# A fused convolution and attention kernel: attention steps and depthwise steps placed on other ticks

## The chip, the cores and the metric

One core of one Trainium2 chip runs the whole program. The metric is the device time of one execution in microseconds, the median of three. Engines are called PE (TensorE, the matrix engine), DVE (VectorE), ACT (ScalarE), POOL (GpSimd) and SP (SyncE, which here only issues transfers).

## The reference, cut to what matters

The input has 32 images of 96 channels and 56 x 56 pixels. Each image goes through two layers, and the batch is normalised at the end:

```
h   = relu(bn(w1 @ x))                       # 96 -> 576 channels
h   = relu(bn(dwconv3x3(h)))                 # 9 taps for each channel
x   = x + bn(w2 @ h)                         # 576 -> 96
mag = abs(rfft2(x)); ca = sigmoid(mlp(pools(convs(mag))))
sa  = sigmoid(convs(mean(x), l2(x), resize(mean(mag))))   # a 56 x 56 map
y   = x * ca * sa
aux = concat(y, coord, resize(mean(abs(rfft2(y)))))
offset, gate, y_base = conv3x3(aux)          # 18 + 50 + 96 output channels
y_def = sum over 9 taps of wd[tap] @ bilinear(y, p + offset[tap])
z   = (1 - gate) * y_base + gate * y_def
out = relu(batchnorm(z over all 32 images) + x)
```

## The kernel before, in words

**The pipeline.** `run` calls `iteration` once for each image, and each iteration is cut into 75 ticks (`TICKS`). An iteration works on three images at once: it samples one (bilinear interpolation and the deformable product), takes the next through the attention stage, and expands the one after that (the 96 to 576 convolution, depthwise taps, projection). Every engine has its own copy of `iteration` and walks the same tick lists in the same order, so nothing is chosen at run time: an engine that waits for a semaphore holds all that its list has behind it.

**Sampling** is the metronome. In each tick POOL issues three indirect gathers (L616), DVE makes six interpolation instructions (`lerp`, L1296: three of 192 elements, three of 96), PE makes three transposes (`turn_samples`, L818), and ACT moves them out of PSUM (L1046). Every third tick PE makes the nine taps of a tile (`taps`, L826), one tick later DVE mixes them with the gate (`mix`, L1304), and one tick after that PE turns the result (`turn_z`, L831). PE handles in tick t the samples that DVE interpolated in tick t - 2. So neither of the two can run more than about two ticks ahead of the other.

**Expansion.** `expand_schedule` spreads the 144 depthwise instructions of an image (`depthwise`, L1164; 18 units of eight taps, the ninth being made by ACT in `first_tap`, L919) over the ticks. It takes a list `other` that says how much DVE work besides depthwise each tick holds, and gives a tick as many depthwise instructions as are left of a common level. `PRODUCTS` then puts the `unit` products (L650 to L653), the first taps, the ReLUs (`relu_unit`, L925) and the two `project` products of each quarter (L664, ten matmul instructions, evacuated by ACT at L879 and added to `xb` by DVE one tick later, `residual`, L1174) at fixed distances from them. All these products go through one PSUM bank, `l0_bank`. `START` is the tick of the iteration in which an image's expansion begins.

**Attention.** `attend_schedule` is a hand-written list of (tick, step). `AHEAD` says how many ticks before the start of an iteration the list begins; tick 22 of the list is tick 14 of the iteration. DVE runs its part of each step one tick later than PE and ACT (`DVE_LAG`). The steps in their order: a Fourier transform of the image (`rows0`, `cols0`), sums and small convolutions that end in the map `sa` (`logits` on DVE, L1208 and L1211; `excite` and `spatial` on ACT, L1007 and L1010; then SP writes the map to memory and reads it back to all partitions, L540 and L542); `scale`, seven DVE instructions (L1221) that make y from x, ca and the map; a Fourier transform of y (`rows1`: L686, L694; `cols1`: L705, L713, with the DVE sum L1187); the corner table (`corners`, 26 steps: PE L796, ACT L1024, and for each pair of them the DVE differences L1233 and L1236, after which SP stores the pair, L561; ACT may refill a pair's buffer once its store has landed); `root1`, `energy1`, `resize1` (the spectrum's mean, gathered by SP through the tile `fek`, L534, and sent through memory into a row of `aux`, L548 and L550); `conv`, 25 steps of nine matmuls (L806), which read that row; and `rows_and_weights`, four DVE pieces that turn the offsets into gather rows and weights and apply the gate. Piece 3 begins by waiting for a sigmoid of ACT (L1038), which itself waits for piece 2. Rows, columns, corners, sums and conv all take turns on two PSUM banks.

Within one tick DVE does: interpolations and depthwise steps in turn, the mix, the statistics, the residual additions, and then the attention steps. PE does: transposes, taps, the turn of z, the products, the attention steps. Within one tick the attention steps stand in the order in which `attend_schedule` puts them, so a `corners` step comes ahead of `energy1` or `resize1` of the same tick. SP walks the same list: for a pair of corners it waits for the second difference of that pair, and what it has to issue for later steps stands behind that wait.

The names and lines that the change touches or that the prediction speaks of: `AHEAD`, `START`, `attend_schedule`, `expand_schedule`; in the engine blocks `product`, `first_tap`, `relu_unit`, `residual`, `attend` and `rows_and_weights`.

Of the kernel before, what the change touches and what calls it, by code (L numbers as in the profile page):

```python
# [34 lines left out]
NT = (H * ST57 + P - 1) // P  # L35
FLAT = NT * P
SHIFT = (0, ST57, 1, ST57 + 1)
GT = -(-(58 * ST57 + 1) // P)
# [93 lines left out]
DVE_LAG = 1  # L132
# [4 lines left out]
TICKS = N_TH  # L137
TAPS1 = TAPS - 1


AHEAD = 8
START = 60
MIDDLE = 28


def attend_schedule():


    out = []

    def put(name, count, first, per_tick=1.0):
        for j in range(count):
            out.append((int(first + j / per_tick), name, j))

    put("rows0", 8, 0, 1.5)
    put("cols0", 9, 5, 1.5)
    put("means", N_MEANS, 11)
    put("sums", N_MEANS, 12)
    for tick, name in ((10, "squares"), (12, "root0"), (13, "energy0"), (14, "pooled"), (16, "resize"), (17, "along_h"), (18, "along_w"),
                       (19, "conv3"), (20, "squeeze"), (20, "logits"), (21, "excite"), (21, "spatial")):  # L160
        put(name, 1, tick)
    put("scale", 7, 22, 1.2)
    put("rows1", 8, 28, 1.4)
    put("cols1", 9, 33, 1.4)
    put("corners", GT, 29, 2.4)
    put("root1", 1, 40)
    put("energy1", 1, 42)
    put("resize1", 1, 43)
    put("conv", NT, 45, 1.05)
    put("rows_and_weights", 4, 69)  # L170
    return sorted(out, key=lambda x: x[0])


ATTEND = attend_schedule()


def attending(tick, at, old):


    return (at, tick + AHEAD) if tick + AHEAD < TICKS else (old, tick + AHEAD - TICKS)  # L180

# [9 lines left out]
def expanding(tick, new, old):  # L191


    return (old, tick + TICKS - START) if tick < START else (new, tick - START)

# [9 lines left out]
def chunks(h):  # L205
    return 4 if UNITS[h][1] == KT - 1 else 2


def expand_schedule():

    other = [1.8] * TICKS
    for t, name, _ in ATTEND:
        other[(t - AHEAD + DVE_LAG) % TICKS] += {"rows_and_weights": 2.5, "corners": 0.4, "scale": 1.5, "cols0": 0.25, "cols1": 0.25, "pooled": 3.0}.get(name, 0)
    weight = [1.0] * (N_U * TAPS1)
    first, end = 2, TICKS - 6
    steps, products = [], []
    span = [(START + age) % TICKS for age in range(first, end)]  # L220
    level = (sum(weight) + sum(other[t] for t in span)) / len(span)
    room = [max(level - other[t], 0.3) for t in span]
    scale = sum(weight) / sum(room)
    t, left = 0, room[0] * scale
    for w in weight:
        while left < w / 2 and t < len(span) - 1:
            t += 1
            left += room[t] * scale
        steps.append(first + t)
        left -= w  # L230
    for h in range(N_U):
        first = steps[TAPS1 * h]
        for c in range(chunks(h)):
            products.append((max(first - 2 - chunks(h) + c, 0) if h else c // 2, "unit", h, c))
        products.append((max(first - 2, 1), "tap", h, 0))
        products.append((steps[TAPS1 * h + TAPS1 - 1] + 1, "relu", h, 0))
    for q in range(4):
        for c in range(2):
            products.append((steps[TAPS1 * LAST_OF[q] + TAPS1 - 1] + 2 + c, "project", q, c))
    return steps, sorted(products, key=lambda x: x[0])  # L240


DW_TICK, PRODUCTS = expand_schedule()
assert PRODUCTS[-1][0] + DVE_LAG < TICKS and ATTEND[-1][0] + DVE_LAG < TICKS
N_DW = len(DW_TICK)
# [31 lines left out]
def build(nc, d, out):  # L277
# [7 lines left out]
    with ExitStack() as ctx:  # L285
# [200 lines left out]
        def _(sp):  # L486
# [9 lines left out]
            def iteration(new, old, at, sa, last):  # L496
                for tick in range(TICKS):
# [11 lines left out]
                    if im is not None:  # L509
                        for st, name, j in ATTEND:  # L510
# [40 lines left out]
                            if name == "corners" and (j % CT == CT - 1 or j == GT - 1):  # L551
# [4 lines left out]
                                if g == 0:  # L556
# [5 lines left out]
                                             cort[:, k, 0:nt, :, :].rearrange("p t a c -> p t (a c)")).then_inc(s_cor[k], 16)  # L562
                    if tick == START - 1 and old is not None:

# [957 lines left out]
```

How the kernel before makes its waits and increments, by code:

```python
def wait(eng, sem, value):  # L109
    if isinstance(value, int) and value <= 0:
        return
    eng.wait_ge(sem, value)
# [371 lines left out]
        @block.sync  # L485
        def _(sp):
            sp.dma_start(xb[:, 0, :], d["x"][0]).then_inc(s_x, 16)
            for dst, src in loads:
                sp.dma_start(dst, src).then_inc(s_const, 16)
            sp.wait_ge(s_zeroed, 1)
            sp.dma_start(aux[C:AUXC, 0:AUXW], d["planes"]).then_inc(s_coord, 16)
            sp.wait_ge(s_x, 16)
            sp.dma_start(xb[:, 1, :], d["x"][1]).then_inc(s_x, 16)
            def iteration(new, old, at, sa, last):
                for tick in range(TICKS):
                    im, n = sampling(tick, LAG_TURN + 1, sa, last)
                    t, rest = divmod(n, 3)
                    if im is not None and rest == 0 and (t % 4 == 3 or t == NT - 1):
                        q = t // 4
                        w = min(ZCH, FLAT - q * ZCH)
                        sp.wait_ge(s_zev, im.at(NT, t + 1))
                        k = im.slot(NZ, q, 2)
                        sp.sem_inc(s_sturn, 1)
                        sp.dma_start(z_d[im.at(1)][:, q * ZCH:q * ZCH + w], zc[:, k, 0:w]).then_inc(s_zst[k], 16)
# [5 lines left out]
                            if name == "scale" and j == 6 and new is not None:  # L513
                                sp.wait_ge(s_y, im.at(7, 7))
                                sp.sem_inc(s_sturn, 1)
                                sp.wait_ge(s_x1st, im.at(16, 16))
                                sp.sem_inc(s_sturn, 1)
```

## Time and profile before

| | us |
|---|---|
| median of three executions | 12418.48 (12406.26 to 12425.34) |
| the profiled execution's own time | 12418.93 |
| its span, first to last instruction | 12416.8 |
| DVE busy | 10395.7 (84%) |
| PE matmul busy | 10033.4 (81%), mean granted clock 0.808 |
| POOL busy | 8003.4 (64%) |
| ACT busy | 5401.4 (44%) |
| the chain that ended last, share of the span | PE 43%, DVE 29%, issue 13%, DMA 7%, ACT 5% |
| first and last interpolation (L1296) starts | 559.8 and 12007.6 |

How to read it: no engine is busy all the time, and the chain that ended last changes between PE and DVE. The digits of the 40 slices are almost the same from slice 3 to slice 37 (DVE 7 to 9, PE 8), because each of the 32 images passes through the same 75 ticks. The normalisation pass over all images fills the last 400 us or so, and the filling of the pipeline the first 560 us. So one image's 75 ticks, some 360 us, are what has to be read.

### The profile page before, as it was taken

To read this page: it belongs to the slowest core of one execution; us is meant where nothing else is said; L and a number is where in the kernel's file an instruction comes from. 1 tells how busy PE (TensorE), PEld (TensorE's weight loads), DVE (VectorE), ACT (ScalarE), POOL (GpSimd) and SP (SyncE) were. 2 spreads that over 40 slices of the span, in tenths; PEclk is the share of its full clock that TensorE was granted. 3 is DMA by queue.
4 is the path that set the end of the run, shared out by engine and by line. 5 is a ranking of instruction groups with operands and counts; after the bars stand their busy time and mean duration, and the time that the engine had idled before them with its cause. 6 is when DMAs were issued, how large, how long until landed. Compare 5 with 4: busy or idle time off the path is not lost.

```text
span 12416.8 us, 203677 instructions
## 1 busy us (share of the span) xinstructions
PE 10033.4 (81%) x60102; PEld 7927.5 (64%) x60102; DVE 10395.7 (84%) x23311; ACT 5401.4 (44%) x10441; POOL 8003.4 (64%) x7204
## 2 busy tenths in 40 slices
PE   5888888888888888888888888888888888888740
PEld 2576666667666666766666676666677666667630
DVE  7788988988898898889889888988988898897642
ACT  3444444444444444444444444444444444444212
POOL 0166676766777676666767666666766677676750
PEclk7788878888887888888787988878888888888755
DMA  0255555555555555555555555555555555555569
GB/s 20 60 152 155 152 154 150 150 146 153 155 153 154 149 149 146 150 155 151 156 149 148 146 154 154 150 153 147 150 147 152 153 151 155 147 146 157 172 191 293
DMA packets 642169, 1869.67 MB, mean 151 GB/s; under 512 B 148071, under 2 KB 258159, under 8 KB 622582
## 3 DMA queue, kind: packets, MB, share of 16 engines
q0 software_dynamic: 460800, 1416.04, 40.4%
q1 hardware_dynamic: 180220, 439.85, 11.5%
q8 instruction: 533, 8.73, 0.3%
q14 instruction: 616, 5.05, 0.1%
HBM read 1573.36 MB, written 280.77 MB: 149 GB/s over the span
## 4 chain that ended last, share of the span: by engine, by line
PE 43%; DVE 29%; issue 13%; DMA 7%; ACT 5%; POOL 2%; SPq 1%; DVEq 0%; ACTq 0%; POOLq 0%
PE bank L806 17%; DVE gbuf L1296 13%; DVE sums L1164 8%; PE bank L826 7%; PE bank L664 6%; PE bank L818 3%; DMA xb<-x_scratch 2%; PE bank L694 2%; DMA abuf<-sa_scratch 2%; PE bank L653 2%; POOL gbuf L616 2%; PE bank L796 1%; PE bank L651 1%; PE bank L686 1%; PE bank L713 1%
## 5 line engine op out<-in xcount | busy, mean ns | idle before, releaser
L616 POOL DMA_INDIRECT gbuf<-corner_scratch,rowi x7200 | 8003.2, 1112 | 4000.1 <-issue 1979.4
L1296 DVE SCALAR_TENSOR_TENSOR gbuf<-gbuf,wts 128x192 f32<-128x192 f32 (+1 forms) x14400 | 4415.4, 361 | 294.6 <-DMA gbuf<-corner_scratch,rowi 245.0
L1164 DVE SCALAR_TENSOR_TENSOR sums<-hbuf,wdw,sums 128x784 f32<-128x784 f32 x3072 | 3171.7, 1032 | 24.6
L826 PE MATMUL bank<-wd,samp 97*128 97x96 f32 x14400 | 2206.1, 321 | 0.6 <-ACT zc L1057 0.6
L806 PE MATMUL bank<-wc,aux 102*128 102x164 f32 x14400 | 2190.1, 308 | 5.8 <-DMA aux<-freq_scratch 5.8
L806 PEld LDWEIGHTS bank<-wc,aux 102*128 102x128 f32 x14400 | 2089.7, 194 | 144.0 <-issue 77.2
L826 PEld LDWEIGHTS bank<-wd,samp 97*128 97x128 f32 x14400 | 2158.8, 238 | 15.9 <-issue 12.6
L1046 ACT ACTIVATE samp<-bank 96x384 f32<-96x384 f32 x2400 | 1162.8, 484 | 1792.5 <-PE bank L818 1780.1
L818 PE MATMUL bank<-ident,gbuf 128*96 128x128 f32 x7200 | 1476.8, 323 | 264.5 <-ACT samp L1046 134.3
L818 PEld LDWEIGHTS bank<-ident,gbuf 128*96 128x96 f32 x7200 | 964.4, 149 | 723.9 <-issue 485.5
L892 ACT ACTIVATE hbuf<-bank,scb 128x448 f32<-128x448 f32 (+1 forms) x1024 | 729.8, 713 | 992.4 <-PE bank L653 574.6
L664 PE MATMUL bank<-dwo,w2t 128*96 128x392 f32 (+1 forms) x2560 | 1021.0, 540 | 138.8 <-ACT hbuf L892 118.3
L653 PE MATMUL bank<-xb,w1t 96*128 96x448 f32 (+1 forms) x1728 | 1017.7, 678 | 110.0 <-ACT hbuf L892 81.7
L831 PE MATMUL bank<-ident,zt 128*96 128x128 f32 x800 | 268.8, 336 | 879.4 <-DVE zt L1304 863.3
L664 PEld LDWEIGHTS bank<-dwo,w2t 128*96 128x96 f32 (+1 forms) x2560 | 407.8, 174 | 693.9 <-issue 524.1
L831 PEld LDWEIGHTS bank<-ident,zt 128*96 128x96 f32 x800 | 110.5, 138 | 995.5 <-DVE zt L1304 977.3
L925 ACT ACTIVATE dwo<-dwo,scb 128x784 f32<-128x784 f32 x576 | 598.3, 1039 | 187.6 <-DVE dwo L1164 163.2
L694 PE MATMUL bank<-dftw,turned 113*96 113x116 f32 (+1 forms) x3584 | 561.9, 312 | 20.5 <-ACT abuf L947 11.7
L879 ACT ACTIVATE w2o<-bank,scb 96x392 f32<-96x392 f32 x256 | 172.8, 675 | 914.7 <-PE bank L664 914.7
L796 PE MATMUL bank<-ident,aux 96*128 96x96 f32 x3328 | 443.9, 267 | 136.0 <-ACT turned L956 44.5
L1174 DVE TENSOR_TENSOR xb<-w2o,xb 96x392 f32<-96x392 f32 x256 | 144.7, 565 | 475.8 <-ACT w2o L879 475.8
L1164 DVE SCALAR_TENSOR_TENSOR sums<-hbuf,wdw,dwo 128x784 f32<-128x784 f32 x512 | 526.0, 1027 | 17.0 <-ACT dwo L919 13.8
(149 smaller groups left out, 10701.2 us busy)
## 6 DMA issues: line engine op xcount, KB each, us to landing
corner_scratch<-cort SPq DMA_DIRECT2D x416, 384.0 KB
gbuf<-corner_scratch,rowi POOLq DMA_INDIRECT x7200
gbuf<-z_scratch SPq DMA_DIRECT2D x32, 1200.0 KB, 12.8
xb<-in_x SPq DMA_DIRECT2D x32, 1176.0 KB, 7.7
x_scratch<-xb SPq DMA_DIRECT2D x32, 1176.0 KB, 5.9
abuf<-sa_scratch SPq DMA_DIRECT2D x32, 1176.0 KB
xb<-x_scratch SPq DMA_DIRECT2D x32, 1176.0 KB, 16.4
out<-dwo SPq DMA_DIRECT2D x32, 1176.0 KB, 8.1
```

The lines of the kernel that those rows point to most:

```text
L616: pool.indirect_dma_start(out=gbuf[:, k, 4 * a:4 * a + 4, :].rearrange("p a c -> p (a c)"), out_offset=None, in_=corner_d[sa.par], in_offs ...
L653: mm = pe.matmul(bank[:, 0:rows * W], w1, xb[:, ex.par, r * W:(r + rows) * W], start=True, stop=True)
L664: mm = pe.matmul(bank[0:C, 0:CH * W], lhs, rhs, start=(k == 0), stop=(k == KT - 1))
L694: mm = pe.matmul(bank[0:C, a * 2 * FQ1:(a + 1) * 2 * FQ1], turned[0:112 + f, j % 2, a, :], dftw57[:, :] if f else dftw[:, :], start=True, ...
L806: mm = pe.matmul(bank[:, a * CO:(a + 1) * CO], aux[:, q:q + P], wc[:, tap, :], start=(tap == 0), stop=(tap == TAPS - 1))
L818: mm = pe.transpose(bank[0:C, a * P:(a + 1) * P], gbuf[:, k, 4 * a, :], ident[:, :])
L826: mm = pe.matmul(y_bank[:, 0:C], samp[:, k, tap, :], wd[:, tap, :], start=(tap == 0), stop=(tap == TAPS - 1))
L892: act.activation(padded(u)[:, r - top:r - top + rows, 1:57], l0_bank[:, 0:rows * W].rearrange("p (r w) -> p r w", w=W), ACT.Relu, scale=sc ...
L925: act.activation(dwtile(q, k), dwtile(q, k), ACT.Relu, scale=scb[:, 2, k:k + 1], bias=scb[:, 3, k:k + 1]).then_inc(s_relu, 1)
L1046: act.activation(samp[0:C, sa.slot(NT, t, 2), 3 * th:3 * th + 3, :].rearrange("p a q -> p (a q)"), s_bank[0:C, 0:3 * P], ACT.Copy).then_in ...
L1164: dve.scalar_tensor_tensor(out=ends if tap == TAPS1 - 1 else acc, in0=hb[:, dy:dy + QUART, dx:dx + W], scalar=wdw[:, k, tap + 1:tap + 2], ...
L1296: ins = dve.scalar_tensor_tensor(out=to, in0=step, scalar=wts[:, sa.par, t, THIRD * th + a, axis:axis + 1], in1=to, op0=ALU.mult, op1=ALU.add)
```

## The change

It moves steps to other ticks and adds or removes no instruction. The whole attention list begins two ticks earlier (`AHEAD` 10 for 8), as does the expansion (`START` 58 for 60). `scale`, `rows1`, `cols1` and what follows get new ticks in the list, so that in ticks of the iteration: `spatial` moves from 13 to 11 while `scale` stays at 14 to 18 (14 to 19 before); `rows1` begins at 19 (20); `corners` runs from 20 to 35 (21 to 31), 1.65 a tick instead of 2.4; `energy1` is at 32 (34) and `resize1` at 34 (35); `conv` runs from 36 to 60 (37 to 59), one a tick; the four pieces of `rows_and_weights` are at 61, 62, 63 and 63 (61, 62, 63 and 64). The list `other` gets other weights, and with it the depthwise steps and products move.

```
-AHEAD = 8
-START = 60
+AHEAD = 10
+START = 58
...
-    put("scale", 7, 22, 1.2)
-    put("rows1", 8, 28, 1.4)
-    put("cols1", 9, 33, 1.4)
-    put("corners", GT, 29, 2.4)
-    put("root1", 1, 40)
+    put("scale", 7, 24, 1.4)
+    put("rows1", 8, 29, 1.4)
+    put("cols1", 9, 34, 1.4)
+    put("corners", GT, 30, 1.65)
+    put("root1", 1, 41)
     put("energy1", 1, 42)
-    put("resize1", 1, 43)
-    put("conv", NT, 45, 1.05)
-    put("rows_and_weights", 4, 69)
+    put("resize1", 1, 44)
+    put("conv", NT, 46, 0.97)
+    for j, tick in enumerate((71, 72, 73, 73)):
+        out.append((tick, "rows_and_weights", j))
...
-    other = [1.8] * TICKS
+    other = [2.05] * TICKS
     for t, name, _ in ATTEND:
-        other[(t - AHEAD + DVE_LAG) % TICKS] += {"rows_and_weights": 2.5, "corners": 0.4, "scale": 1.5, "cols0": 0.25, "cols1": 0.25, "pooled": 3.0}.get(name, 0)
+        other[(t - AHEAD + DVE_LAG) % TICKS] += {"rows_and_weights": 2.6, "corners": 0.55, "scale": 0.7, "cols0": 0.36, "cols1": 0.36, "pooled": 4.0, "logits": 0.7}.get(name, 0)
```

Both lists are computed when the program is built. Evaluated with the old and the new constants they give these depthwise steps for each tick of the iteration:

| ticks | before | after |
|---|---|---|
| 0 to 9 | 2 2 3 2 3 2 3 0 3 3 | 2 2 3 3 2 0 3 3 2 3 |
| 10 to 19 | 2 3 3 3 2 1 1 1 1 1 | 3 2 2 3 3 1 2 1 2 2 |
| 20 to 29 | 2 2 2 2 1 2 2 1 1 1 | 3 2 1 2 2 1 2 1 1 2 |
| 30 to 39 | 2 2 1 3 3 2 3 3 3 2 | 1 1 2 2 2 2 2 3 2 3 |
| 40 to 49 | 3 3 2 3 3 2 3 3 3 2 | 3 2 3 3 2 3 3 2 3 3 |
| 50 to 59 | 3 3 2 3 0 0 0 0 0 0 | 2 3 0 0 0 0 0 0 0 0 |
| 60 to 69 | 0 0 0 1 0 0 3 3 2 3 | 3 2 1 0 0 3 3 2 3 3 |
| 70 to 74 | 3 2 3 2 3 | 2 2 3 2 2 |

The `project` products of the four quarters, before: ticks 8, 9, 24, 25, 43, 44, 55, 56; after: 5, 6, 20, 21, 41, 42, 53, 54. The first tap of the next image's first unit is made by ACT in tick 61 before and 59 after, so that DVE can begin its depthwise steps in tick 63 before and 60 after.

## Rows read from the trace of the kernel before

**Rows 1.** Who DVE waited for, whole run: us in total, times, longest us
```profile
DVE xb L1174 <- ACT w2o L879: 475.8, 168, 9.2
DVE zt L1304 <- PE bank L826: 286.3, 86, 6.7
...
DVE cort L1233 <- ACT cort L1024: 230.0, 144, 4.2
DVE mag L1187 <- ACT sqb L965: 159.5, 82, 4.4
DVE aux L1221 <- DMA abuf<-sa_scratch: 142.5, 31, 6.5
```

**Rows 2.** Timeline around the map: start us, us, engine, line, [idle before <- releaser]
```profile
5334.37 0.34 ACT L1010 ACTIVATE samap<-qmap,svec 56x56 f32<-56x56 f32 x1 [3.03 <-DVE qmap L1211]
...
5345.49 1.28 DVE L1221 SCALAR_TENSOR_TENSOR aux<-xb,vecs,abuf 96x448 f32<-96x448 f32 x2 [4.98 <-DMA abuf<-sa_scratch]
```

**Rows 3.** Timeline, two DVE ticks of three depthwise steps begin
```profile
5319.35 1.07 DVE L1296 SCALAR_TENSOR_TENSOR gbuf<-gbuf,wts 128x192 f32<-128x192 f32 x3
...
5323.98 1.07 DVE L1296 SCALAR_TENSOR_TENSOR gbuf<-gbuf,wts 128x192 f32<-128x192 f32 x3
```

**Rows 4.** Who DVE waited for, one image, 5365 to 5421 us
```profile
DVE cort L1233 <- ACT cort L1024: 5.3, 4, 2.4
DVE mag L1187 <- ACT sqb L965: 4.3, 2, 3.3
DVE xb L1174 <- ACT w2o L879: 3.3, 2, 2.2
```

**Rows 5.** Timeline of PE in the corner stretch, ticks 20 to 26
```profile
5364.93 1.83 PE L686 MATMUL bank<-ident,aux 96*113 96x96 f32 x8 [2.81 <-DVE aux L1221]
...
5368.30 0.85 PE L818 MATMUL bank<-ident,gbuf 128*96 128x128 f32 x3
...
5387.21 3.69 PE L664 MATMUL bank<-dwo,w2t 128*96 128x392 f32 x10 [0.89 <-ACT hbuf L892]
...
5390.83 0.64 PE L686 MATMUL bank<-ident,aux 96*113 96x96 f32 x4
...
5393.29 0.49 PE L818 MATMUL bank<-ident,gbuf 128*96 128x128 f32 x3
...
5398.99 1.03 PE L694 MATMUL bank<-dftw,turned 113*96 113x116 f32 x8
...
5403.95 0.49 PE L818 MATMUL bank<-ident,gbuf 128*96 128x128 f32 x3
```

**Rows 6.** The start of the conv stretch: us, busy (x count) of PE, PEld, DVE, ACT, POOL, PE clock, DMA
```profile
5447.00:5457.00 10.00, 9.93 (x39) 8.63 (x40) 9.93 (x22) 4.36 (x7) 6.43 (x7) 0.50 0.47 126
```

**Rows 7.** The project products of that image: ns min/median/max, first and last start
```profile
L664 PE MATMUL bank<-dwo,w2t x80: 489/492/962, 5302.7 to 5547.0; 128*96 128x392 f32 x64, 64*96 64x392 f32 x16
```

**Rows 8.** Timeline of SP and PE around resize1
```profile
5441.75 2.82 SPq L534 DMA_DIRECT2D fek<-abuf  x4
...
5447.07 0.40 PE L761 MATMUL bank<-resz,fek 29*56 29x56 f32 x2 [0.58 <-DMA fek<-abuf]
```

**Rows 9.** Timeline of PE, one conv tick: its first instruction and the next tick's
```profile
5477.51 0.49 PE L818 MATMUL bank<-ident,gbuf 128*96 128x128 f32 x3
...
5483.01 0.49 PE L818 MATMUL bank<-ident,gbuf 128*96 128x128 f32 x3
```

**Rows 10.** Timeline at both ends of the conv stretch
```profile
5447.41 0.87 PE L818 MATMUL bank<-ident,gbuf 128*96 128x128 f32 x3
...
5565.73 0.32 DVE L1304 SCALAR_TENSOR_TENSOR zt<-bank,gate,ybase 128x96 f32<-128x96 f32 x1 [6.37 <-PE bank L826]
...
5568.05 0.49 PE L818 MATMUL bank<-ident,gbuf 128*96 128x128 f32 x3
...
5569.20 0.94 ACT L919 ACTIVATE dwo<-hbuf,wdw 128x784 f32<-128x784 f32 x1
```

**Rows 11.** Timeline, the gate's sigmoid
```profile
5580.18 0.32 ACT L1038 ACTIVATE gate<-gatem,dg2b 128x25 f32<-128x25 f32 x1 [3.88 <-DVE gatem L1276]
```

## The prediction

> **What bounds the kernel now.** I read three views in this order. First, who DVE waited for over the whole run [rows 1]: five waits sum to 1294 us, or 40.4 us for each of 32 images. An image takes 357.7 us by the starts of the first and last interpolation in the table above ((12007.6 - 559.8)/32, the last images being shorter), so the rest, more than 315 us, is DVE's own work. The work is the same after the change; only the waits can move. Second, the timeline of one image, where the waits stand in three places. DVE waits 5.0 us at `scale` for the map to come back from memory [rows 2]; in the mean 4.5 (142.5/32) [rows 1]. It waits 12.9 us in the stretch where the second transform, the corner table and two `project` products fall together [rows 4], 16 in the mean as worked out below. What is left of the 40.4, some 19 or 20, lies nearly all in the conv stretch, where PE makes products and taps late; the last of these waits is 6.4 us [rows 10]. Elsewhere DVE is bound: a tick with three depthwise steps takes 4.63 us [rows 3], which I read as six interpolations, 1.62, and three steps of 1.0. Third, PE's clock: it is at half speed, 1.2 GHz, in the first 10 us of the conv stretch [rows 6], and a matmul of `project` takes 0.49 us at full speed and up to 0.96 at half [rows 7].
>
> The sum is made against the profiled execution's own 12418.9 us; the median shown, 12418.5, is the same for this purpose. A measurement of this kernel can tell 0.2%, 25 us, from no change.
>
> **The change, part by part, for one image.**
>
> *Map wait, -4.5.* The sigmoid begins at 5334.4 and `scale` at 5345.5, 11.1 us later, of which 5.0 is idle [rows 2]. After, three ticks (2, 3 and 3 depthwise steps: 3.7, 4.8, 4.6) and most of a fourth, 3.3 us, lie between: 16.4 us. The wait goes, with 5 us to spare. What hides the round trip is depthwise work that the new weights put there; if two of its steps were missing, the wait would still be gone. Bounds: 3.5, if the transfers are slower for starting beside other traffic, and 4.5.
>
> *Corner stretch, -2.9.* Count from the moment when DVE has ended the last `scale`, and ask for each DVE tick how much later its input comes than DVE's own work would reach it; the largest such lag is what the stretch costs. After, it is largest at corners 6 and 7, DVE tick 25. DVE's work up to there: six ticks of sampling at 1.62, 9.7; eleven depthwise steps at 0.99, 10.9; two residual additions, 1.1; three earlier pairs of corners, 3.3; two mixes, 0.5: 25.5 us. PE's: the first two row steps 3.4 (5364.93 to 5368.30); five sets of transposes and two turns 2.8; taps twice, 4.0; `project` twice, 7.4 (3.69 each); the row steps and corners of ticks 20 to 23, 11.1 (one row step with two corners is 2.46, 5390.83 to 5393.29); the last row step, the first column steps and one corner, 4.5 (4.96 with two corners, 5398.99 to 5403.95); one unit, 1.9 [rows 5]. That is 35.1, and 0.4 for the evacuation: 35.5. The lag is 10.0 us. That holds for the clock of the image shown. Its waits at L1233 and L1187 are 9.6 us [rows 4] against 12.2 in the mean (389.5/32) [rows 1]; with an estimate of 0.6 for L1174 the mean image pays 3.2 more, 16.1 in all, which I put down to full speed coming later. The same 3.2 makes 13.2 of 10.0: 2.9 less than before. The stretch does not get free because the two `project` products, in ticks 24 and 25 before, now fall in 20 and 21, ahead of nearly all corners. Bounds: no slow clock at all, a lag of 10.0 and a gain of 6; both products at half speed, twice 3.6 more on 10.0 and some for the rows, a loss of 2.
>
> Here the Trainium skill has a rule that speaks against this weight on the clock: "TensorE: Matmul & The Clock Gate", Part 1, tells to leave the ramp penalty out of a model since it is under 1% of a typical span. In this trace the 10 us at half speed [rows 6] cost some 5 us of 358 in the conv stretch alone, over 1%, so the sum keeps the clock's share; left out, the corner stretch would give 6 instead of 2.9.
>
> *Conv stretch, +4.9.* From PE's tick 36 to its tick 61 are 120.6 us (5447.41 to 5568.05) [rows 10], and PE has no idle time in them that matters. The content stays, but for one half unit, -0.7. Before, DVE's last wait ends 118.3 us in (5565.73) [rows 10], at the mix of tick 61. After, DVE has depthwise steps in tick 60, and they wait for ACT's first tap of tick 59. A conv tick with taps and half a unit takes 5.50 (5477.51 to 5483.01) [rows 9]: 0.33 for the transposes, 2.0 taps, 0.7 unit, 2.5 conv. So ticks 59 (with a turn) and 60 (with taps) are 2.9 and 4.9, and PE's tick 59 begins at 120.6 - 0.7 - 7.8 = 112.1. The first tap ended 2.1 us after its tick's transposes before (5568.05, and 5569.20 + 0.94) [rows 10]; with the evacuation of a turn in between, 2.3: at 114.4. So DVE is let go 3.9 us earlier than before. But its own work up to there is shorter by 8.4: 42 depthwise steps instead of 49, 7.0; a tick of sampling with a mix less and what else lies in it, 2.5; one pair of corners more, -1.1. That makes 4.5 us more waiting. And the start of the stretch: SP reaches `energy1` only behind its wait for corners 20 and 21, which DVE ends with tick 33. Then comes that store, 0.4, and from the first transfer of `fek` to the product 5.3 us (5441.75 to 5447.07) [rows 8]. DVE needs 4.8 for tick 34 (two steps, a pair of corners), so `resize1` starts 0.9 us into DVE's tick 35, and 2.4 later, behind transposes, a turn and corner 25, PE begins tick 36, 0.3 us ahead of DVE's; before it was 0.7 ahead. Queued behind that product are PE's ticks 35 and 36 with their taps, which DVE's mix of tick 37 awaits with 5 us to spare. Together 4.5 + 0.4 = 4.9. Bounds: +2.5 if SP's order cost nothing and the first tap came at once; +6.5 if the half clock at the start lasts 3 us longer.
>
> *Gate, +0.4.* Pieces 2 and 3 stand in one DVE tick, so DVE now waits for the sigmoid between them: 0.32 and the way there and back [rows 11]. The table load ahead of it is done while ACT waits. ACT now holds its queue one tick longer; PE's next transposes wait with it, and the mix of tick 67 has over 5 us to spare. Bounds 0 and 1.
>
> *The rest, 0.* The first transform, the pooled sums, the load of x and the store of x1 move as a block. POOL's gathers are busy for 3.3 us a tick (8003.4/2400, from the table), and after the change no tick in which DVE is bound falls under 3.6. Filling and the last pass keep their content, 10 us either way.
>
> **Sum.** -4.5 - 2.9 + 4.9 + 0.4 = -2.1 us an image, times 31 images: -65 us. 12418.9 - 65 = 12354.
>
> **Rivals.** *The corner stretch pays off in full* (0.20): full speed comes before `project`, as in the image shown, and stays. Then the lag is 10.0, the stretch gives 6.1 and an image -5.3: 12255. For it: the stretch now begins with dense work. Against it: the mean over the images is 3.2 above the shown one. This is also where the skill's rule on the ramp leads. *Slower, the products collide at half clock* (0.20): both `project` products are made while PE is still at 1.2 GHz, in ticks 20 and 21, right after the ticks of `scale` in which PE has little to do. Twice 3.6 more and a slow first set of rows put the lag at corners 6 and 7 to some 18.2, so an image costs 2.1 + 4.9 + 0.4 - 4.5 = +2.9: 12509. It decides from 2.9 us of extra PE time over the forecast on, which is when an image becomes 0.8 us slower. For it: a matmul of `project` did take 0.96 us once [rows 7]. *The map is late all the same* (0.04), because `logits` or the sigmoid wait for PE: the 4.5 come back, 12493. The forecast (0.56) has its own range of 12295 to 12420.
>
> **How the numbers follow.** The forecast's own range is -4.0 to 0 us an image: its terms are known to 1 or 2 us each and do not all err one way. Of its 0.56, 0.41 is faster than 12394 and 0.15 within 25 us. The first rival adds 0.17 to faster and 0.03 to within 0.2% (its gain may be met by a longer half clock later); the other two are slower. That gives 0.58, 0.18 and 0.24. The range reaches from the first rival's centre, 12255, to 12470, which leaves out half of that rival and a little over half of the slower ones.
>
> **What would show it.** Right: no wait of L1221 for the map; waits of L1233 and L1187 lower than 389.5 us together, with those of L1174 ahead of them in the stretch; a new wait of L1164 for ACT's L919 of 5 us or more an image in place of L1304's last one; one wait of some 0.5 us for L1038; SP's `fek` transfers right behind a corner store. Wrong: L1221 still waiting; a clock that is full when the row steps begin; or DVE's tick 60 without a wait.

## The result and the profile after

The changed kernel takes 12319.84 us, median of four runs (12315.95 to 12328.07); the kernel before took 12412.37 beside it (four runs, 12403.3 to 12425.34). The ratio is 0.9927, its 95% interval 0.9913 to 0.9941: 93 us less by the medians, where 65 were forecast. The profiled execution has a span of 12317.5 us against 12416.8, with the same mean clock (0.809 and 0.808) and nearly the same busy time of DVE (10378.9 and 10395.7 us).

First the view with which the prediction began, who DVE waited for over the whole run (us in total, times, longest us). Lines behind 166 have numbers one higher than before.

```profile
DVE xb L1175 <- ACT w2o L880: 407.1, 151, 10.3
DVE gbuf L1297 <- DMA gbuf<-corner_scratch,rowi: 348.3, 218, 5.7
...
DVE cort L1234 <- ACT cort L1025: 264.8, 102, 3.5
DVE zt L1305 <- PE bank L827: 182.8, 96, 3.7
DVE sums L1165 <- ACT dwo L920: 176.4, 32, 12.7
DVE mag L1188 <- ACT sqb L966: 88.9, 61, 5.3
...
DVE gatem L1281 <- ACT gate L1039: 13.6, 32, 0.5
```

Against [rows 1]: the wait for the map is gone, 142.5 us. L1234 and L1188 have 353.7 together where their lines had 389.5. There are two new waits, 5.5 us an image for the first tap and 0.4 for the gate's sigmoid. The waits for PE's taps (L1305) lost 103.5 us. The second line is POOL's gathers, 245.0 us before:

```profile
DVE gbuf L1296 <- DMA gbuf<-corner_scratch,rowi: 245.0, 162, 7.4
```

In the 20 images of the table below this wait grows from 0.5 to 3.5 us an image, at ticks 54, 58 and 60; most of what is left of both sums stands in the last three images. At those places DVE has no depthwise step to do, and three gathers of some 0.95 us, with 0.30 between them, take POOL 3.8 us a tick where the six interpolations take DVE 1.9:

```profile
5497.92 1.88 DVE L1297 SCALAR_TENSOR_TENSOR gbuf<-gbuf,wts 128x192 f32<-128x192 f32 x6
5498.06 1.08 POOL L617 DMA_INDIRECT gbuf<-corner_scratch,rowi  x1 [0.30 <-issue]
5499.45 0.94 POOL L617 DMA_INDIRECT gbuf<-corner_scratch,rowi  x1 [0.30 <-issue]
...
5501.17 1.07 DVE L1297 SCALAR_TENSOR_TENSOR gbuf<-gbuf,wts 128x192 f32<-128x192 f32 x3 [1.37 <-DMA gbuf<-corner_scratch,rowi]
```

The prediction had compared the gathers only with the ticks in which DVE is bound.

The map's round trip is now covered. These three lines of the timeline (start, duration) are the sigmoid, the read back and the first `scale`, 15.6 us after the sigmoid where 16.4 were worked out, with no idle time in brackets:

```profile
5275.90 0.34 ACT L1011 ACTIVATE samap<-qmap,svec 56x56 f32<-56x56 f32 x1
...
5278.28 0.31 SPq L543 DMA_DIRECT2D abuf<-sa_scratch  x1
...
5291.45 1.27 DVE L1222 SCALAR_TENSOR_TENSOR aux<-xb,vecs,abuf 96x448 f32<-96x448 f32 x2
```

A place that the prediction did not have is PE's ticks 32 to 36. PE's timeline (in brackets the idle time before, and what ended it):

```profile
5373.35 0.58 PE L819 MATMUL bank<-ident,gbuf 128*96 128x128 f32 x3 [3.17 <-ACT samp L1047]
...
5380.04 1.72 PE L731 MATMUL bank<-mag,ones 96*32 96x448 f32 x8 [2.39 <-ACT cort L1025]
...
5382.36 3.99 PE L827 MATMUL bank<-wd,samp 97*128 97x96 f32 x18
...
5392.54 0.27 PE L762 MATMUL bank<-resz,fek 29*56 29x56 f32 x2 [1.32 <-ACT cort L1025]
...
5394.44 4.00 PE L827 MATMUL bank<-wd,samp 97*128 97x96 f32 x18
...
5400.02 4.81 PE L807 MATMUL bank<-wc,aux 102*128 102x164 f32 x18
5404.66 0.49 PE L819 MATMUL bank<-ident,gbuf 128*96 128x128 f32 x3
5404.99 0.82 PE L654 MATMUL bank<-xb,w1t 96*128 96x392 f32 x2
5405.66 2.67 PE L807 MATMUL bank<-wc,aux 102*128 102x164 f32 x18
```

PE idles twice in tick 32, and then nine taps take 3.99 us in tick 33 and 4.00 in tick 36, and the first convolution 4.81; the second one takes 2.67. The windows of those two stretches show the clock (us, busy and count of PE, PEld, DVE, ACT, POOL, then PE's clock):

```profile
5381.00:5389.00 8.00, 8.00 (x39) 6.54 (x33) 4.64 (x11) 3.28 (x6) 2.84 (x3) 0.50 0.42 136
5394.00:5405.00 11.00, 11.00 (x47) 10.35 (x48) 10.93 (x26) 2.42 (x4) 7.27 (x7) 0.53 0.62 181
```

It is the lower level, 1.2 GHz. Ahead of the second stretch PE had idled for no more than 1.32 us and 0.23 us. DVE pays for it in tick 34, at the corners:

```profile
5386.39 0.32 DVE L1305 SCALAR_TENSOR_TENSOR zt<-bank,gate,ybase 128x96 f32<-128x96 f32 x1 [1.03 <-PE bank L827]
5389.76 0.56 DVE L1234 TENSOR_TENSOR cort<-cort 128x384 f32<-128x384 f32 x1 [3.05 <-ACT cort L1025]
```

**One image in the mean.** The table is worked out from the traces: for the images 8 to 27 I cut DVE's time at the first interpolation of each tick, and summed the idle time ahead of its instructions (over 0.06 us) by tick. "Image" is the mean time from one image's start to the next. The columns are DVE ticks. Each row is one execution: the one of e6 was the fastest of its five, 16 us under their median, and the one of e1 the slowest of its six, 16 us above, which is 0.5 us an image.

| kernel | image | 0-11 | 12-18 | 19-23 | 24-30 | 31-35 | 36-43 | 44-51 | 52-60 | 61-74 |
|---|---|---|---|---|---|---|---|---|---|---|
| before | 362.7 | 1.8 | 4.5 | 4.9 | 11.2 | 0 | 0 | 2.0 | 9.1 | 7.0 |
| after | 360.4 | 2.4 | 0 | 8.2 | 1.2 | 4.0 | 4.2 | 0 | 18.0 | 0.7 |
| e1 scale early | 361.6 | 2.7 | 3.2 | 5.9 | 1.2 | 4.0 | 4.0 | 0 | 18.0 | 1.3 |
| e3 weights alone | 362.2 | 1.5 | 2.9 | 9.3 | 6.6 | 0 | 0 | 4.2 | 8.5 | 7.0 |
| e4 corners dense | 359.5 | 2.7 | 0 | 7.6 | 6.1 | 0 | 2.1 | 0 | 17.9 | 0.6 |
| e7 project late | 360.3 | 3.2 | 0 | 3.0 | 5.8 | 4.1 | 3.6 | 0 | 18.1 | 0.8 |
| e5 conv dense | 367.4 | 2.2 | 0 | 8.1 | 1.2 | 4.1 | 6.5 | 0 | 20.7 | 3.2 |
| e6 gate single | 365.4 | 2.3 | 0 | 10.2 | 0.5 | 4.0 | 2.4 | 3.5 | 20.9 | 0.1 |
| e10 conv spread alone | 367.9 | 2.7 | 4.2 | 5.3 | 9.8 | 0 | 0 | 1.1 | 9.9 | 12.7 |
| e8 energy early | 355.6 | 2.9 | 0 | 8.1 | 1.3 | 1.8 | 1.7 | 0 | 18.1 | 0.6 |
| e11 energy early, corners dense | 358.5 | 2.1 | 0 | 7.6 | 6.3 | 0 | 1.4 | 0 | 18.1 | 0.7 |
| e9 depthwise in conv | 357.9 | 1.8 | 0.3 | 8.7 | 2.8 | 5.4 | 0 | 0 | 16.6 | 0.4 |
| e12 depthwise from 57 | 356.1 | 5.6 | 0 | 5.0 | 1.9 | 1.4 | 2.9 | 0 | 16.8 | 0.9 |

An image is 2.3 us shorter, 72 us in 31 images. The other 27 of the 99 us between the two profiled spans lie at both ends: the first interpolation starts 10.9 us earlier (548.9 for 559.8); the first four images take 1429.2 us for 1447.6, 9 more than four times 2.3; the three images that start 29th to 31st gain 21, 14 more than three times 2.3. The images between the fourth and the table's first gain 5 less than four times 2.3, and what stands behind the last three gives back 3.

### The profile page after: what moved, and what is told of

Same layout as the page of the kernel before. It is cut to its first block, busy times and chain, and to the rows that moved or that the text cites. A ratio compares the mean times of both kernels' runs of the same rounds, so it can differ in the third digit from the quotient of the medians.

```text
span 12317.5 us, 203677 instructions
## 1 busy us (share of the span) xinstructions
PE 9971.1 (81%) x60102; PEld 7983.4 (65%) x60102; DVE 10378.9 (84%) x23311; ACT 5364.5 (44%) x10441; POOL 8139.1 (66%) x7204
## 4 chain that ended last, share of the span: by engine, by line
PE 44%; DVE 32%; issue 13%; ACT 5%; DMA 4%; POOL 2%; DVEq 0%; SPq 0%; ACTq 0%; POOLq 0%
PE bank L807 16%; DVE gbuf L1297 14%; DVE sums L1165 8%; PE bank L827 8%; PE bank L665 6%; PE bank L819 3%; PE bank L654 3%; DMA xb<-x_scratch 2%; PE bank L695 2%; DVE dwo L1165 2%; POOL gbuf L617 2%; PE bank L652 1%; DVE aux L1222 1%; PE bank L797 1%; PE bank L714 1%
## 5 line engine op out<-in xcount | busy, mean ns | idle before, releaser
L617 POOL DMA_INDIRECT gbuf<-corner_scratch,rowi x7200 | 8138.9, 1130 | 3764.1 <-issue 2031.7
L1165 DVE SCALAR_TENSOR_TENSOR sums<-hbuf,wdw,sums 128x784 f32<-128x784 f32 x3072 | 3169.6, 1032 | 19.3
L807 PE MATMUL bank<-wc,aux 102*128 102x164 f32 x14400 | 2216.1, 310 | 3.4 <-DMA aux<-freq_scratch 3.4
L827 PEld LDWEIGHTS bank<-wd,samp 97*128 97x128 f32 x14400 | 2166.3, 239 | 16.4 <-issue 13.3
L665 PE MATMUL bank<-dwo,w2t 128*96 128x392 f32 (+1 forms) x2560 | 971.4, 518 | 96.7 <-ACT hbuf L893 73.8
L1165 DVE SCALAR_TENSOR_TENSOR sums<-hbuf,wdw,dwo 128x784 f32<-128x784 f32 x512 | 528.2, 1032 | 188.9 <-ACT dwo L920 176.4
L714 PE MATMUL bank<-dfth,turned 112*96 112x112 f32 x3712 | 484.9, 274 | 96.4 <-ACT turned L957 74.4
L797 PEld LDWEIGHTS bank<-ident,aux 96*128 96x128 f32 x3328 | 368.0, 156 | 288.6 <-ACT sqb L966 101.6
L695 PE MATMUL bank<-dftw,turned 113*96 113x116 f32 (+1 forms) x3584 | 532.4, 301 | 21.1 <-ACT abuf L948 14.4
## 6 DMA issues: line engine op xcount, KB each, us to landing
xb<-x_scratch SPq DMA_DIRECT2D x32, 1176.0 KB, 16.6
```

The costliest lines, as they stand in the source:

```text
L617: pool.indirect_dma_start(out=gbuf[:, k, 4 * a:4 * a + 4, :].rearrange("p a c -> p (a c)"), out_offset=None, in_=corner_d[sa.par], in_offs ...
L665: mm = pe.matmul(bank[0:C, 0:CH * W], lhs, rhs, start=(k == 0), stop=(k == KT - 1))
L695: mm = pe.matmul(bank[0:C, a * 2 * FQ1:(a + 1) * 2 * FQ1], turned[0:112 + f, j % 2, a, :], dftw57[:, :] if f else dftw[:, :], start=True, ...
L797: mm = pe.transpose(bank[:, a * C:(a + 1) * C], aux[0:C, q:q + P], ident[0:C, 0:C])
L807: mm = pe.matmul(bank[:, a * CO:(a + 1) * CO], aux[:, q:q + P], wc[:, tap, :], start=(tap == 0), stop=(tap == TAPS - 1))
L827: mm = pe.matmul(y_bank[:, 0:C], samp[:, k, tap, :], wd[:, tap, :], start=(tap == 0), stop=(tap == TAPS - 1))
```

## The experiments

All are compared by their ratio to the kernel before, run on the same chip; after is 0.9927. Most intervals reach 0.0013 to 0.0018 to either side (e5's 0.0024), so a difference of under some 0.002 between two ratios can't be told from none.

### The parts undone one by one

**Scale back behind the map.**
```
-    put("scale", 7, 24, 1.4)
+    put("scale", 7, 22, 1.4)
```


> The changed kernel, but `scale` begins one tick behind the map again (22 instead of 24; the depthwise steps are levelled anew around it). Theory: the two ticks (2 and 3 depthwise steps, some 8.5 us of DVE's work) were the cover of the map's round trip. Without them DVE has about 8 us of own work where the round trip wants 11.1, so the wait at `scale` comes back at 3 to 4.5 us an image, 100 to 145 us in the whole run, and nothing gives it back later, since PE and ACT wait for the scaled map too: 12320 + 120 = 12440. Rival: the corner stretch behind it gives the time back, as DVE then waits less for PE there: within 25 us of 12320, though the wait at `scale` is back.

Measured: 12356.15 us, ratio 0.9941 (0.9927 to 0.9954). Its waits of DVE:

```profile
DVE xb L1175 <- ACT w2o L880: 359.6, 122, 10.3
...
DVE cort L1234 <- ACT cort L1025: 225.0, 93, 3.8
...
DVE aux L1222 <- DMA abuf<-sa_scratch: 106.6, 32, 6.2
```

The wait comes back as worked out, 3.3 us an image, but L1175 and L1234 together give back 87.3 us of the 106.6. By the table an image is 1.2 us longer, not 3.2: ticks 19 to 23 wait 2.3 less. Even these 1.2 are not sure, as the ratio is only 0.0014 above that of after, some 0.6 us an image, and the two intervals overlap. My theory ("nothing gives it back later") fell. What DVE awaits there are in part products such as `project` (L1175), which do not hang on `scale`; I take it that a DVE that comes later therefore waits less.

**The weights undone, and the weights alone.**
```
-    other = [2.05] * TICKS
+    other = [1.8] * TICKS
```
The dictionary of weights goes back with it. In e3 it is the reverse edit, on the kernel before.

> The changed kernel's order of the attention stage with the old weights of the depthwise planner. Two more depthwise steps lie in ticks 26 to 35 and one in ticks 0 to 13, three fewer in ticks 14 to 18; the conv stretch keeps its 45. Theory: the new weights earn nothing; the three stretches wait as long as after the change, and steps that move from DVE-bound ticks into the corner stretch hide there: 12320 or up to 2 us an image less, 12260 to 12330. Rival: the levelling earns the gain, and without it the time is near that of before, over 12380.

> The kernel before with nothing but the new weights of the depthwise planner. Ticks 14 to 18 get five steps more, ticks 26 to 35 three fewer and the tick ahead of `scale` one fewer. Theory: the weights help only together with the new order. The wait for the map grows by 1 us an image, and the stretch with the corner table waits 1 to 3 us more because steps that stood in its waits now stand where DVE is bound: 12412 + 60 to 120, some 12500. Rival: the levelling by itself earns part of the gain: 12400 or less.

Measured: e2 12312.94, ratio 0.9914 (0.9901 to 0.9927); e3 12418.58, ratio 1.0002 (0.9989 to 1.0016). The weights earn nothing that could be told, in either order. For e3 I had forecast a loss and missed: the map's wait did not grow but shrank (4.5 to 2.9), the two `project` products moved to ticks 22 and 23, and the corner stretch waits as long in sum (15.9 for 16.1), only earlier. The depthwise steps moved along the stretch, and the sum of the waits stayed.

**The corner table dense again.**
```
-    put("corners", GT, 30, 1.65)
+    put("corners", GT, 30, 2.4)
```


> The changed kernel with the corner table at 2.4 a tick as before, from the same first tick; everything else stays. Theory (the two places of the corner stretch trade): the waits of DVE ticks 21 to 26 grow by 1 to 3 us an image, since more corners stand ahead of the row steps, and the new wait of DVE tick 34 (4.0 us an image) shrinks by 2 to 4, since the table is written four ticks earlier: 12320 within 40 us. Rival: the spread table is what earned the gain of the corner stretch, and all of it and more comes back: 12400 or over, with the wait of tick 34 unchanged.

Measured: 12316.03, ratio 0.9916 (0.9903 to 0.9929). As the theory had it: ticks 19 to 30 wait 13.7 instead of 9.4, tick 34 nothing instead of 4.0. Undone alone, the spread of the corner table takes nothing from the gain.

**The convolution dense again, and the gate's pieces with it.**
```
-    put("conv", NT, 46, 0.97)
+    put("conv", NT, 46, 1.05)
```
and in e6 also
```
-    for j, tick in enumerate((71, 72, 73, 73)):
+    for j, tick in enumerate((70, 71, 72, 73)):
```


> The changed kernel with the convolution at 1.05 a tick as before (23 ticks instead of 26), from the same first tick; the gate's pieces and everything else stay. Theory: PE is the bound of the conv stretch, so what counts is how much of it stands ahead of the first tap of the next image (tick 59). With 1.5 convolution steps of 2.5 us more ahead of it, DVE's new wait for ACT's first tap grows by 2.5 to 3.7 us an image, and the waits behind it shrink by about 1: 12320 + 60, within 12340 and 12430. Rival: only the sum of PE's work counts: within 25 us of 12320.

> As the kernel with the convolution at 1.05 a tick, and the gate's four pieces one to a tick again (70, 71, 72, 73). Theory: the wait for the sigmoid between pieces 2 and 3 (13.6 us in the whole run) goes, and nothing else: 13 us under the kernel with the convolution at 1.05. Rival: with piece 0 a tick earlier, DVE's 2.6 us a piece stand beside the three depthwise steps that wait for the first tap, which brings up to 2.5 us an image.

Measured: e5 12521.28, ratio 1.0085 (1.0062 to 1.0109), 201 us above after and slower than before; e6 12500.65, ratio 1.0059 (1.0043 to 1.0075). The place of e5's theory was right and its size, 60, far too small. The table has three parts: 2.3 us in tick 43 (two convolution steps now stand in tick 36, so one more of 2.7 us is ahead of the `project` products that DVE awaits), 2.7 in ticks 52 to 60, about as forecast in size (but only 1.2 of it at the first tap, and 1.8 at the mix of tick 58), and 2.5 in ticks 61 to 74, which I had thought would shrink. PE's timeline of e5 behind the last convolution shows the third:

```profile
5609.13 0.51 PE L819 MATMUL bank<-ident,gbuf 128*96 128x128 f32 x3
5614.12 0.45 PE L832 MATMUL bank<-ident,zt 128*96 128x128 f32 x1 [4.48 <-DVE zt L1305]
...
5616.31 4.00 PE L827 MATMUL bank<-wd,samp 97*128 97x96 f32 x18
```

and the same place in after, where the convolution of tick 60 stands:

```profile
5510.60 2.70 PE L807 MATMUL bank<-wc,aux 102*128 102x164 f32 x18
5513.14 0.49 PE L819 MATMUL bank<-ident,gbuf 128*96 128x128 f32 x3
...
5516.30 2.15 PE L827 MATMUL bank<-wd,samp 97*128 97x96 f32 x18
```

With the convolution done two ticks early, PE idles 4.5 us for DVE, which itself waits for the first tap, and the taps behind it are made at half clock. PE's mean clock in tick 64 is 0.50 for 0.74 in after, and DVE waits 2.65 us in tick 71 for PE's first transform. So I take it that the last convolutions serve twice: they fill PE's time while DVE waits for the first tap, and the taps behind them are made at full clock. In e6 the wait for the sigmoid is gone, 0.4 us an image or 13 us; the medians differ by 21, and with these intervals nothing more can be said.

**The projects four ticks later.**
```
-products.append((steps[TAPS1 * LAST_OF[q] + TAPS1 - 1] + 2 + c, "project", q, c))
+products.append((steps[TAPS1 * LAST_OF[q] + TAPS1 - 1] + 2 + c + 4 * (q == 1), "project", q, c))
```


> The changed kernel with the two `project` products of the second quarter four ticks later, in PE ticks 24 and 25, where they stood before; all else stays. Theory: the 8.0 us an image that DVE waits in ticks 21 and 22 are these two products (3.7 us each) ahead of the rows and corners; they go, and as much comes back in ticks 25 and 26. The clock then rises to full later than in PE tick 20, since the dense product is no longer there: in 21 to 23, as before. Together 12320 within 30 us. Rival 1: behind the first rows the products are hidden, and the gain is 3 us an image, 12230. Rival 2: full speed does not hang on these products; it still comes in tick 20.

Measured: 12337.73, ratio 0.9931 (0.9915 to 0.9948). The waits of ticks 19 to 23 fall from 8.2 to 3.0, and ticks 24 to 30 go from 1.2 to 5.8: the products cost the same in either place. PE's mean clock in tick 20 is 0.73 instead of 0.88, but full in tick 21 in both: full speed does not hang on them in this kernel (rival 2), though tick 20 is slower without them.

### One part of the change alone, on the kernel before

```
-    put("conv", NT, 45, 1.05)
-    put("rows_and_weights", 4, 69)
+    put("conv", NT, 45, 0.97)
+    for j, tick in enumerate((70, 71, 72, 72)):
+        out.append((tick, "rows_and_weights", j))
```


> The kernel before with the convolution at 0.97 a tick instead of 1.05, and the gate's pieces in 70, 71, 72 and 72; the map, the corner table, the weights and the two starts stay as before. Undone in the changed kernel, the spread cost 7.0 us an image, part of it by half clock in PE ticks 65 to 67 and a wait of 2.65 us in DVE's first transform. Theory: it does the same here, as the last wait of 6.5 us in tick 61 falls behind fewer convolution steps: 3 to 6 us an image less, 12275, within 12220 and 12330, which is all that the whole change gained or more. Rival: the spread only pays back what the depthwise start two ticks earlier costs, and is worth nothing without it: within 25 us of 12412.

Measured: 12539.79, ratio 1.0113 (1.0094 to 1.0131), and both theories miss. An image has 5.2 us more. DVE's waits of one image from tick 60 on are, in this kernel,

```profile
DVE sums L1165 <- ACT dwo L920: 5.7, 1, 5.7
DVE zt L1305 <- PE bank L827: 4.0, 1, 4.0
DVE mag L1188 <- ACT sqb L966: 2.5, 1, 2.5
```

where before had one of 6.4 [rows 10]. The planner now puts three depthwise steps in tick 62, and the tap they need is made in tick 61, from units that PE makes behind 23 of the 25 convolution steps. In after the tap is made two ticks earlier (`START` 58). So the spread convolution is worth 7.0 us an image in the changed kernel, and costs 5.2 in the one before: it has no price of its own. That the early first tap is what it needs beside it is my reading of the tick of the 5.7 us wait; the tap was not moved alone.

### The wait of tick 34, and a faster kernel

```
-    put("root1", 1, 41)
-    put("energy1", 1, 42)
-    put("resize1", 1, 44)
+    put("root1", 1, 40)
+    put("energy1", 1, 41)
+    put("resize1", 1, 43)
```


> The changed kernel with `root1`, `energy1` and `resize1` one tick earlier each (40, 41 and 43). Theory: DVE's wait in tick 34 (4.0 us an image), which I had not forecast, is the energy chain made at half clock, with ACT held by a table load and a square root between the corners; one tick earlier it overlaps the last column step, and the resizing product no longer stands right ahead of the convolution: 1 to 2 us an image less, 12280, within 12250 and 12305. Rival: PE is behind in that stretch whatever the order: within 15 us of 12320.

Measured: 12173.33 us (12157.85 to 12182.08), ratio 0.9794 (0.9778 to 0.9810), 147 us under after by the medians (165 by the ratios) where I had forecast 40. PE's timeline of e8 in the same ticks:

```profile
5300.87 1.72 PE L731 MATMUL bank<-mag,ones 96*32 96x448 f32 x8 [5.59 <-ACT mag L971]
...
5305.92 2.15 PE L827 MATMUL bank<-wd,samp 97*128 97x96 f32 x18
...
5315.50 2.15 PE L827 MATMUL bank<-wd,samp 97*128 97x96 f32 x18
...
5320.93 4.08 PE L807 MATMUL bank<-wc,aux 102*128 102x164 f32 x18 [2.37 <-DMA aux<-freq_scratch]
```

PE idles in one piece of 5.59 us in tick 31, is at half clock for a tick and a half, and is back at full for both sets of taps. In the mean of 20 images:

| | clock in PE ticks 31 to 36 | taps of 33 and 36, us | first convolution, us |
|---|---|---|---|
| after | 0.94 0.54 0.50 0.78 0.98 0.52 | 3.99, 3.99 | 4.76 |
| e8 | 0.73 0.56 1.00 0.67 0.50 0.89 | 2.15, 2.22 | 3.57 |
| e4 | 1.00 0.89 0.53 0.53 0.51 0.54 | 3.88, 4.01 | 4.39 |
| e11 | 0.74 0.51 0.97 1.00 0.87 0.54 | 2.20, 4.11 | 4.31 |

These matmuls get shorter by 1.84, 1.77 and 1.19 us. In all, the same 126 matmul instructions of ticks 31 to 36 keep PE busy for 21.6 us in e8 and for 28.8 in after, though PE idles 1.6 us more in e8. The image is 4.8 us shorter (360.4 to 355.6): 2.2 of it in tick 34's wait, 2.5 in tick 43's. I had taken the order of the chain for the cost; it was the clock in which the steps behind it fall. In e8 the clock falls a second time too, in ticks 34 and 35, but no taps and no convolution stand there. The Trainium skill ("TensorE: Matmul & The Clock Gate", Part 1) puts the ramp penalty at under 1% of a typical kernel's span, in a paragraph on the first matmuls of a kernel. Here the clock falls anew in every image, and the shift of one small chain under it is worth 4.8 us of 360, or 1.3%.

The three runs that follow try to add to e8.

**The corner table dense, on e8 (e11).**
```
-    put("corners", GT, 30, 1.65)
+    put("corners", GT, 30, 2.4)
```


> The kernel with the energy chain one tick earlier, and with the corner table at 2.4 a tick. The gain of the earlier chain came from the clock: with it the transposed taps of PE ticks 33 and 36 took 2.15 and 2.22 us instead of 3.99 each, and the first convolution 3.57 instead of 4.76. Theory: it needs the corners of ticks 31 to 35 to keep PE busy behind the energy products. With the table done by tick 30, PE is at half clock in ticks 33 to 36 as in the run with the dense table alone (0.53, 0.53, 0.51, 0.54), and the gain of 4.8 us an image is mostly lost: 12300, within 12270 and 12330. Rival: what counts is the place of the energy chain, and the two add up: 12150, within 12120 and 12180.

Measured: 12275.79, ratio 0.9904 (0.9887 to 0.9921), within the theory's 12300 ± 30. The mechanism is only half of it: in ticks 33 to 35 PE is at full clock, against what I wrote; but the taps of tick 36 and most of the first convolution are at half. PE is busy 2.1 us less in ticks 31 to 36 than in e4, and the gain over e4 is 0.9 us an image.

**More depthwise steps in the conv stretch, on e8 (e9).**
```
-    ... "pooled": 4.0, "logits": 0.7}.get(name, 0)
+    ... "pooled": 4.0, "logits": 0.7, "conv": -0.5}.get(name, 0)
```


> The kernel with the energy chain one tick earlier (12173 in its run), and in the depthwise planner a weight of -0.5 for each convolution step, which puts 50 steps instead of 45 into ticks 36 to 60 (two fewer in 19 to 25, one fewer each in 0 to 13, 26 to 35 and 61 to 74). Theory: PE is the bound of the conv stretch and DVE waits 20 us an image in it, so steps moved there are hidden but for the units that PE makes for them (0.4 us a step), and 1.0 us each is saved where DVE is bound: 1 to 2.5 us an image, 12120, within 12090 and 12150. Rival: the units bring PE as much as DVE gains, or the corner stretch waits longer for want of the three steps: within 20 us of 12173.

Measured: 12261.67, ratio 0.9890 (0.9873 to 0.9907), 88 us by the medians above e8 (119 by the ratios), where 50 less was expected. The conv stretch did hide work: its waits fall by 3.2 us (1.7 and 1.5). But ticks 24 to 35 wait 5.1 more. Their taps are at half clock again (tick 33: 3.48 us for 2.15), with other unit products standing between them.

**The depthwise work one tick earlier, on e8 (e12).**
```
-START = 58
+START = 57
...
-    first, end = 2, TICKS - 6
+    first, end = 2, TICKS - 5
```


> The kernel with the energy chain one tick earlier (12173), and the depthwise work of an image begins one tick earlier (57; its last step stays where it was), so the first tap is made in PE tick 58 and five steps instead of three lie in DVE ticks 59 and 60. It tests the step of the forecast by which a stretch's cost is PE's work up to the latest releasing product less DVE's own work up to there. Theory: the release moves to PE's transposes of tick 61. Up to them DVE now has two steps more (2.0), and PE about nothing more; DVE waits less by 1 to 2 us an image, of which the earlier projects may take half a us: 12135, within 12110 and 12160, with the wait for the first tap below 3 us and one at the mix of tick 61. Rival: the first tap still lets DVE go last, with one convolution less ahead of it and one tick of sampling more behind it (the forecast's +4.9 turned back in part): 3 us or more an image, 12080 or less. Second rival: the products are shifted against the clock's dips in PE ticks 31 to 36, and the gain of the earlier chain is lost: over 12200.

Measured: 12201.13, ratio 0.9842 (0.9828 to 0.9856), slower than e8. The first tap still lets DVE go last, a tick earlier (L1165 in tick 59, 5.2 us), so the theory's place was wrong; ticks 52 to 60 give 1.3 us, and not the 3 of the first rival. Tick 43 takes back 1.2 (taps of tick 36: 3.26 us for 2.22), and a new wait of 4.1 us for a `project` stands in tick 5, while ticks 19 to 23 wait 3.1 less. What makes that new wait wasn't tried. An image is only 0.5 us longer than in e8, some 16 us in all; as much again lies at the beginning, where the first interpolation starts 14.8 us later (556.0 for 541.2). e8 stays the fastest kernel: 2.1% under before and, by the ratios, 1.3% under after.

## Why the prediction came out as it did

The steps in their order, an image's us as forecast and as the table shows them:

| step | forecast | in the trace |
|---|---|---|
| map wait | -4.5 | -4.5 |
| corner stretch | -2.9 (16.1 to 13.2) | -2.7 (16.1 to 13.4) |
| conv stretch | +4.9 | +4.2 (18.0 to 22.2) |
| gate | +0.4 | +0.4 |
| the rest | 0 | +0.6 in ticks 0 to 11, -0.5 of DVE's own work |
| image | -2.1 | -2.3 |

The conv stretch counts the waits of before's ticks 45 to 61 and of after's ticks 43 to 60. DVE's own work is its busy time in the whole run, 16.8 us less, which the prediction held to be the same; the 0.2 that are left are small waits behind tick 61. The image agrees to 0.2 us, and the signs of the prediction's list came out: no wait for the map; a wait of 5.5 us for the first tap in place of the mix's, of which 5.15 stand here behind ACT's tap:

```profile
5506.42 0.94 ACT L920 ACTIVATE dwo<-hbuf,wdw 128x784 f32<-128x784 f32 x1
5507.40 1.04 DVE L1165 SCALAR_TENSOR_TENSOR sums<-hbuf,wdw,dwo 128x784 f32<-128x784 f32 x1 [5.15 <-ACT dwo L920]
```

and SP's `fek` transfers right behind a corner store:

```profile
5377.19 5.00 SPq L562 DMA_DIRECT2D corner_scratch<-cort  x2
5382.47 2.83 SPq L535 DMA_DIRECT2D fek<-abuf  x4
```

**What was mis-sized.** The 65 us are less than the interval of the ratio allows (73 to 108), though the time is inside the stated range. The sum leaves out some 27 us that do not repeat with the images: "Filling and the last pass keep their content" held for the content but not for the time, as the first interpolation comes 10.9 us earlier, the first four images gain 9 us more than those of the table and the 29th to 31st 14 more. With the 0.2 us an image that is the way from 65 to the 99 between the two spans. Why the images at the ends gain more was not looked into.

**What was wrong inside a term that came out right.** "The lag is 10.0 us ... the same 3.2 makes 13.2": the 3.2 was for a clock that rises late, as before (0.51 and 0.62 in the first two ticks with rows). It rose early (0.50 in tick 19, where the rows now begin, 0.88 in 20, full in 21), and the stretch waits 9.4 by tick 30, as by the rival that pays off in full. The missing 4.0 is tick 34: the prediction asked for DVE's latest input once, at corners 6 and 7, and not again behind PE's idle times at the energy chain, where the clock falls a second time. Two errors of about 4 us met, so it was luck that this term came out. In the conv stretch the 4.2 hold 3.0 us of new waits for POOL's gathers, to which the prediction gave nothing; the stretch's end was where it had put it, at the first tap. The rival of projects colliding at half clock did not come about, as the clock was up for nearly all of them (4.1 and 3.6 us in the mean).

**What the sum of waits can't say.** The terms add up as a description, but they are not prices. Undone alone, the map's 3.2 us were worth between nothing and 1.2 (e1), the spread corners and the weights nothing (e4, e2), the spread convolution 7.0 (e5), or minus 5.2 in the kernel before (e10). So of the parts tried, the convolution's late end is the one without which the changed kernel is slower than the one before, and I had charged its stretch as a pure loss of 4.9. It is no gain by itself. Against before, the corner stretch waits 2.4 to 3.2 us less whichever way its corners and products are spread (after, e4, e7). Which of the earlier `AHEAD`, `START` and rows brings the gain is open: none of them was tried alone.

**How well the expectations did.** In e2, e4 and e7 the time came out within the theory's bounds, and e6 was 21 us under e5 where 13 were expected; for e7 the claim that the clock rises later held only in part. e1 followed its rival in the mechanism, though its median lies 36 us above after where the rival allowed 25; e11 came out within its bounds by half of its mechanism. In e5 and e8 the sign was right and the size was off by a factor of three or more; e3 was forecast slower and is the same, and e9, e10 and e12 have the other sign. In e8, e9 and e12 the traces show matmuls that change between the two levels of PE's clock, which the sum of lags holds fixed.

## What to carry to other kernels

A wait that vanishes from the profile is worth only what does not come back at the next product that is late for another reason: undo the part and read the whole image before booking it. Where a matrix engine has a low and a high clock, look for the dense steps (here taps and first convolution) that stand just behind its idle times; moving a small chain by one tick out of 75 gave more (147 us) than the whole hand-made reordering (93). And try a part of a schedule both ways, undone in the new one and alone in the old one, as it may show the other sign.

## What the runs showed of the hardware

Two idle times of 3.17 and 2.39 us on PE within 7 us were followed by 1.2 GHz through two ticks and, after a short rise, again in tick 36; one idle time of 5.59 us (e8) was followed by a shorter stretch at 1.2 GHz, full speed in tick 33, and a second fall in ticks 34 and 35 (0.67 and 0.50). Ahead of the second fall the longest idle time of PE was 1.32 us in the one kernel and 1.74 in the other. Nine taps take 2.15 us at full and 3.99 at half clock, a convolution 2.67 and up to 4.81. What exactly decides when the clock falls the second time is not settled by these runs.
